# Gated cross-attention block on one core: scores ahead of the last tile's transposes, turns overlapped and unrolled

### What is the reference?

```python
# x (4, 1024, 256), ctx (4, 77, 256), 16 heads of 64, F = 1024
def xattn(q_in, ctx):
    q = (q_in @ Wq + bq).reshape(b, sq, 16, 64)
    k = (ctx @ Wk + bk).reshape(b, 77, 16, 64)
    v = (ctx @ Wv + bv).reshape(b, 77, 16, 64)
    attn = softmax(einsum('bqhd,bkhd->bhqk', q, k) / 8)
    out = einsum('bhqk,bkhd->bqhd', attn, v).reshape(b, sq, 1024) @ Wo + bo + q_in
    return layernorm(out, 1e-5) * ln_gamma + ln_beta
def ffn(u):                    # bit_linear: rows rounded to 127 steps of their maximum,
    h = bit_linear(u, w1)      # weights to -1, 0, 1 times their mean
    h = silu(depthwise_conv1d(h, conv_w, conv_b))   # 3 taps along the sequence
    return bit_linear(h, w2)
x = x + tanh(g_xattn) * xattn(layernorm(x), ctx)
x = x + tanh(g_ffn) * ffn(layernorm(x))
```

### What does the change do?

Every engine's stream is written out for the four batches, with no loop. In slot s TensorE issues the scores of tile s among the transposes of tile s - 1, and mixes tile s - 1 after them. The slots go on across the batches: the last tile of batch b is transposed and mixed in slot 0 of batch b + 1, the key folds of b + 1 are issued in slot 7 of b, and the value folds in slots 0 and 1. The hidden part of batch f runs in slots 2 to 5 of batch f + 1, and its scale, quantising and down projection in slots 0 and 1 of batch f + 2. x is loaded into x_rows, apart from the sum X; u has a buffer of its own. The rows xn and the scaling of y move from VectorE to GpSimd. The maximum over the hidden rows is taken in two halves. The down projection uses two banks, the folds of keys three. The diff is cut to its core.

```diff
+        x_rows = sb("x_rows", [P, NT, D])
+        u = sb("u", [P, NT, D])
+        tanh_buf = sb("tanh_buf", [P, S])
...
-        Z = sb("Z", [P, NF, S])
-        zmax = sb("zmax", [P, S])
+        Z = sb("Z", [P, NF + 1, S])
...
+    QUANT_DVE = [0, 1, 2, 3, 4, 5]
+    QUANT_POOL = [6, 7]
+    WIDEN = [0, 6, 1, 2, 7, 3, 4, 5]
+    SILU_POOL = [0, 2, 4, 6]
+    SILU_DVE = [1, 3, 5, 7]
...
-        down_banks = [pS[:, 0, :], pS[:, 1, :], pS[:, 2, :], pH[:, 0:BANK], pH[:, BANK:S]]
-        fold_banks = [pT[0][:, :], pT[1][:, :], pO[:, :], pS[:, 0, :], pS[:, 1, :], pS[:, 2, :]]
-        NB = len(fold_banks)
-        ND_BANKS = len(down_banks)
+        fold_banks = [pS[:, g, :] for g in range(3)]
+        down_banks = [pH[:, 0:BANK], pH[:, BANK:S]]
+        all_banks = fold_banks + [pT[0][:, :], pT[1][:, :], pO[:, :]] + down_banks
...
+            def load(b, h):
+                wait(sp, x1_ready, b - 1, halves[h].stop - 1, NT)
+                sp.wait_ge(x_in, 16 * (2 * b + h))
+                sp.dma_start(x_rows[:, halves[h], :], x_v[b, :, halves[h], :]).then_inc(x_in, 16)
+            def store(f, h):
+                wait(sp, res_done, f, halves[h].stop - 1, NT)
+                if f:
+                    sp.wait_ge(out_stored[h], 16 * f)
+                sp.dma_start(out_v[f, :, halves[h], :], X[:, f % 2, halves[h], :]).then_inc(out_stored[h], 16)
+            for b in range(B + 1):
+                if 1 <= b < B:
+                    load(b, 1)
+                if b >= 2:
+                    for h in range(2):
+                        store(b - 2, h)
+                if b + 1 < B:
+                    load(b + 1, 0)
+            for h in range(2):
+                store(B - 1, h)
...
+            def normalised_row(b, t):
+                last_use = {0: NX, 1: NX + 1, 2: NX + 2}.get(t, t)
+                if t < NX:
+                    wait(pool, y_ready, b - 1, last_use, NT)
+                else:
+                    wait(pool, y_ready, b, t - NX, NT)
+                pool.tensor_scalar(xn[:, t % NX, 1:1 + D], x_rows[:, t, :], mv[:, 0, t, 0:1], rstd[:, 0, t:t + 1],
+                                   ALU.subtract, ALU.mult).then_inc(xn_ready, 1)
...
+                pool.tensor_scalar(yt, yt, y_mv[:, t % 2, 0:1], y_rstd[:, t % 2, :], ALU.subtract, ALU.mult)\
+                    .then_inc(yn_ready, 1)
...
+            def first_slot(b):
+                exponent(b, 0, 0)
+                if b:
+                    p_copy(b - 1, NT - 1, 1)
+                x_high(b, 1)
+                exponent(b, 0, 1)
+                if b >= 2:
+                    scale_out(b - 2)
+                if b:
+                    p_copy(b - 1, NT - 1, 2)
+                    rounded_rows(b - 1, 0)
+                if b >= 2:
+                    widen(b - 2, WIDEN[0])
+                value_block(b, 3)
+                value_block(b, 4)
+                exponent(b, 0, 2)
+                value_block(b, 5)
+                value_block(b, 6)
+                if b >= 2:
+                    widen(b - 2, WIDEN[1])
+                value_block(b, 7)
+                if b >= 2:
+                    for n in range(2, 5):
+                        widen(b - 2, WIDEN[n])
+                value_rows(b, 8)
+                value_rows(b, 9)
+                if b >= 2:
+                    widen(b - 2, WIDEN[5])
+                    widen(b - 2, WIDEN[6])
+                p_copy(b, 0, 0)
+                if b >= 2:
+                    widen(b - 2, WIDEN[7])
...
+                c = slice(q * S // 4, (q + 1) * S // 4)
+                rows = slice(0, NF // 2) if half == 0 else slice(NF // 2, NF + 1)
+                nc.vector.tensor_reduce((tanh_buf if half else zmax)[:, c], Z[:, rows, c].rearrange("p j s -> p s j"), AX,
+                                        ALU.max, apply_absolute_value=True).then_inc(zmax_done, 1)
...
+            def first_slot(b):
+                softmax_max(b, 0, 0)
+                if b >= 2:
+                    hidden_scales(b - 2)
+                softmax_max(b, 0, 1)
+                if b:
+                    u_scales(b - 1, 0)
+                    row_stats(1, b - 1, NT - 2)
+                softmax_max(b, 0, 2)
+                softmax_reciprocal(b, 0, 0)
+                if b >= 2:
+                    quantise(b - 2, 0)
+                softmax_reciprocal(b, 0, 1)
+                x_low(b, 1)
+                if b >= 2:
+                    quantise(b - 2, 1)
+                for i in range(5):
+                    value_rows(b, i)
+                if b >= 2:
+                    quantise(b - 2, 2)
+                value_rows(b, 5)
+                softmax_reciprocal(b, 0, 2)
+                value_rows(b, 6)
+                if b:
+                    y_rows(b - 1, NT - 1)
+                value_rows(b, 7)
+                if b == 0:
+                    late_piece(0)
+            def second_slot(b):
+                softmax_max(b, 1, 0)
+                if b >= 2:
+                    for j in (3, 4, 5):
+                        quantise(b - 2, j)
+                softmax_max(b, 1, 1)
+                if b:
+                    row_stats(1, b - 1, NT - 1)
+                    row_variance(1, b - 1, 1)
+                softmax_max(b, 1, 2)
+                if b >= 2:
+                    result(b - 2, 0)
+                    result(b - 2, 1)
+                softmax_reciprocal(b, 1, 0)
+                if b >= 2:
+                    for t in (2, 3, 4):
+                        result(b - 2, t)
+                if b:
+                    u_scales(b - 1, 1)
+                if b >= 2:
+                    result(b - 2, 5)
+                softmax_reciprocal(b, 1, 1)
+                x_low(b, 2)
+                if b >= 2:
+                    result(b - 2, 6)
+                    result(b - 2, 7)
+                for t in range(NT // 2, NT):
+                    row_stats(0, b, t)
+                y_rows(b, 0)
+                if b:
+                    u_low(b - 1, 0)
+                    u_low(b - 1, 1)
+                if b == 0:
+                    late_piece(1)
...
-                for s in range(NT + TAIL_SLOTS):
-                    if attend:
-                        if s < NT:
-                            scores(s, 0)
-                            if feed and 1 <= s <= NF // 2:
-                                hidden(2 * s - 2)
-                            scores(s, 1)
-                        if 1 <= s <= NT:
-                            p_transposed(s - 1, 2)
-                        if 1 <= s < NT - 1:
-                            x_transposed(s + 1)
-                        if s < NT:
-                            scores(s, 2)
-                        if s == 0:
-                            fold_values()
-                    if feed:
-                        if not attend and 1 <= s <= NF // 2:
-                            hidden(2 * s - 1)
-                        if s == SCALE_AT + 1:
-                            scale_broadcast()
-                    if attend and 1 <= s <= NT:
-                        for c in range(3):
-                            mixed(s - 1, c)
-                            if c == 0 and feed and s <= NF // 2:
-                                hidden(2 * s - 1)
-                    if feed and s == SCALE_AT:
-                        hidden_max_transposed()
-                    if attend and s < NT:
-                        p_transposed(s, 0)
-                        p_transposed(s, 1)
-                    if feed:
-                        if not attend and s < NF // 2:
-                            hidden(2 * s)
...
-            turn(0, True, False, first=True)
-            with pe.Fori(1, B) as b:
-                turn(b, True, True)
-            turn(B, False, True)
...
+            def first_slot(b):
+                scores(b, 0, 0)
+                if b:
+                    p_transposed(b - 1, NT - 1, 0)
+                scores(b, 0, 1)
+                if b:
+                    p_transposed(b - 1, NT - 1, 1)
+                scores(b, 0, 2)
+                x_transposed(b, 1)
+                if b >= 2:
+                    scale_broadcast(b - 2)
+                if b:
+                    mixed(b - 1, NT - 1, 0)
+                    p_transposed(b - 1, NT - 1, 2)
+                    mixed(b - 1, NT - 1, 1)
+                values(b, 0)
+                if b:
+                    mixed(b - 1, NT - 1, 2)
+                for i in range(1, 7):
+                    values(b, i)
+            def second_slot(b):
+                scores(b, 1, 0)
+                for i in range(7, NKT):
+                    values(b, i)
+                p_transposed(b, 0, 0)
+                scores(b, 1, 1)
+                p_transposed(b, 0, 1)
+                scores(b, 1, 2)
+                x_transposed(b, 2)
+                mixed(b, 0, 0)
+                if b >= 2:
+                    for t in range(4):
+                        down(b - 2, t)
+                p_transposed(b, 0, 2)
```

(235 more changed lines are left out.)

1332 lines of the change are left out of this document (557 added, 775 removed).

### Where does the old version spend its time?

One profiled execution on the slowest core, in us unless ns is written; L12 is line 12 of the kernel. 1 busy time (PEld: TensorE's weight loads), 2 busy tenths in 40 slices (PEclk: granted clock), 3 DMA queues, 4 the chain that ended last, 5 costly groups with the idle time before them and its releaser, 6 DMA issues.

```text
span 675.4 us, 9923 instructions
## 1 busy us (share of the span) xinstructions
PE 538.1 (80%) x2671; PEld 445.3 (66%) x2671; DVE 478.3 (71%) x1028; ACT 421.4 (62%) x1498; POOL 313.1 (46%) x351
## 2 busy tenths in 40 slices
PE   4978987977899977876999976668999779647245
PEld 3666876866688865755788866556888658435123
DVE  1274577436578879857678788975678798758967
ACT  1356664656798842766798943558888636558314
POOL 2022447361347853752268843933367825830021
PEclk9979998997999977966999987888999988769667
DMA  7500000011000000120000000030000000010001
GB/s 271 184 2 1 0 2 0 2 57 37 1 1 0 1 1 0 33 95 32 0 0 0 0 0 32 0 126 1 0 0 1 0 0 1 11 52 0 0 0 63
DMA packets 14682, 17.10 MB, mean 25 GB/s; under 512 B 1490, under 2 KB 13609, under 8 KB 14633
## 3 DMA queue, kind: packets, MB, share of 16 engines
q1 hardware_dynamic: 14633, 16.60, 7.2%
HBM read 12.41 MB, written 4.19 MB: 25 GB/s over the span
## 4 chain that ended last, share of the span: by engine, by line
issue 32%; POOL 24%; PE 19%; DVE 16%; ACT 7%; DMA 1%; POOLq 1%; SPq 0%; DVEq 0%; ACTq 0%
POOL E L515 8%; PE pO L1394 4%; POOL zmax L501 4%; ACT E L675 4%; PE pS L1385 3%; POOL y L528 2%; POOL y L526 2%; POOL y_rstd L519 2%; DVE zmax L1070 2%; DVE Z L1091 2%; PE pH L1421 1%; POOL Z L493 1%; DVE Z L1052 1%; DVE Z L1044 1%; POOL X L531 1%
## 5 line engine op out<-in xcount | busy, mean ns | idle before, releaser
L675 ACT ACTIVATE E<-pS,smax 128x77 f32<-128x77 f32 x512 | 159.5, 370 | 37.1 <-DVE smax L980 37.0
L515 POOL TENSOR_TENSOR E<-E,srec 128x462 f32<-128x462 f32 (+1 forms) x96 | 87.8, 920 | 157.9 <-DVE srec L986 157.7
L1394 PE MATMUL pO<-vo_sb,pT_sb 128*128 128x256 f32 x640 | 145.3, 379 | 0.0
L1394 PEld LDWEIGHTS pO<-vo_sb,pT_sb 128*128 128x128 f32 x640 | 119.7, 190 | 15.3
L675 ACT ACTIVATION_READ_ACCUMULATOR E<-pS,smax 128x1 f32 x512 | 128.7, 252 | 0.0
L619 ACT ACTIVATE pT_sb<-pT 128x512 f32<-128x512 f32 (+1 forms) x96 | 50.3, 534 | 68.9 <-PE pT L1371 68.2
L1385 PE MATMUL pS<-qk_hi,xT_hi 128*128 128x462 f32 (+1 forms) x192 | 79.5, 417 | 3.4 <-DVE xT_lo L920 3.4
L980 DVE TENSOR_REDUCE smax<-pS 128x6 f32<-128x462 f32 (+1 forms) x96 | 55.5, 582 | 33.5 <-PE pS L1385 33.4
L1385 PE MATMUL pS<-qk_lo,xT_hi 128*128 128x462 f32 (+1 forms) x192 | 73.2, 385 | 0.0
L1371 PE MATMUL pT<-ident,E 128*128 128x128 f32 x320 | 54.3, 296 | 18.5 <-POOL E L515 17.5
L1371 PEld LDWEIGHTS pT<-ident,E 128*128 128x128 f32 x320 | 40.8, 151 | 32.4 <-POOL E L515 20.0
(11 more groups left out here) (196 smaller groups left out, 1102.5 us busy)
## 6 DMA issues: line engine op xcount, KB each, us to landing
X<-in_x SPq DMA_DIRECT2D x8, 512.0 KB, 3.5
out<-X SPq DMA_DIRECT2D x8, 512.0 KB, 2.9
E<-in_x SPq DMA_DIRECT2D x3, 512.0 KB, 4.5
Z<-in_L_xattn_Wk SPq DMA_DIRECT2D x1, 1024.0 KB, 5.8
Z<-in_L_xattn_Wv SPq DMA_DIRECT2D x1, 1024.0 KB, 6.6
Z<-in_L_xattn_Wq SPq DMA_DIRECT2D x1, 1024.0 KB, 8.8
wo_sb<-in_L_xattn_Wo SPq DMA_DIRECT2D x1, 1024.0 KB, 6.5
Z<-in_L_ffn_w SPq DMA_DIRECT2D x1, 1024.0 KB, 7.3
```

The source lines that it names most:

```text
L515: pool.tensor_tensor(e, e, r, ALU.mult).then_inc(probs_ready, 1)
L675: last = nc.scalar.activation(E[:, t % 2, h * NK:(h + 1) * NK], pS[:, g, at:at + NK], ACT.Exp, bias=smax[:, t % 2, h:h + 1], accum_out=ssu ...
L1394: last = nc.tensor.matmul(pO[:, 0:D], pT_sb[:, k0 + k, :], vo_sb[:, k0 + k, :], start=(k0 + k == 0), stop=(k0 + k == NKT - 1))
```

### How fast was the old version?

| what | value |
|---|---|
| time, median of 3 runs | 676.07 us (675.39 to 679.15) |
| the profiled execution's own time | 677.32 us |
| its span | 675.4 us |
| TensorE (PE) busy | 538.1 us, 80% |
| VectorE (DVE) busy | 478.3 us, 71% |
| ScalarE (ACT) busy | 421.4 us, 62% |
| GpSimd (POOL) busy | 313.1 us, 46% |
| mean granted TensorE clock | 0.886 |

### What happened to the run time?

The kernel now needs 4.7% less time.

The kernel took 645.37 us (median of 4 runs, 645.27 to 646.19) against 675.73 us: a ratio of 0.9532, interval 0.95 to 0.9564. That is 30.4 us less; 622 us was predicted, with a range of 598 to 654.

A forecast was written before the change was run, and what follows sets the result against it. The prediction took TensorE to set the pace in mid-turn and to starve around the turn's end. From 676 us it took 69 us for three turns and added 15 us for the drain: 622 us, range 598 to 654.

The forecast's parts named there:

- TensorE sets the pace in mid-turn and starves at the turn's end: TensorE busy all 10.00 us between 220 and 230 us, but only 13.93 of 20 us at 240 to 260.
- Two thirds of TensorE's idle time come back: In 220 to 360 us, 15 of TensorE's 22 us idle were to be regained.
- The clock rises to 0.95, worth 8 us a turn: In 220 to 360 us, TensorE's average clock rises from 0.88 to about 0.95, taking some 8 us off 118 busy.
- 23 us for each of three turns, 69 us: Less idle time and a higher clock together save 23 us in each of three turns, 69 us in all.
- VectorE's strictly ordered stream: VectorE, already busy 105.00 of 140 us, now mixes both chains in order, so not all idle time returns.
- 15 us more in the drain: At the kernel's end, the last batch but one's quantising and down projection, little covered, add about 15 us.
- The way to slower, a lock step in slots 0 and 1: In each turn's first two slots, five in-order streams wait in turn; turns stay 146 us, total 691 us; slower: chance 0.10.

### Why was the prediction right in direction and too large in size?

A turn (0 to 3) runs the attention of one batch, in slots 0 to 7, one for each tile; a slot is counted from the first maximum over the scores of its tile to that of the next tile.

**The main cause.** The change is faster because work of the next batch runs while the last tile of a batch and the feed-forward chain are finished. From slot 7 to the next slot 0 the kernel took 33.0, 44.9 and 42.2 us before and 16.0, 14.4 and 14.5 us after: 75.2 us less, part of it for work that now lies in the slots behind. With the last tile, the key folds and the next batch's first x put back between the turns it took 674.6 us against 645.4 us; with the scale, quantise and down chain alone put back there, 685.5 us; with both, 693.6 us. So either overlap, when taken away, costs about as much as the change gains or more. They are not to be added, for both fill the same gap: 29.2 + 40.1 us alone, 48.2 us together. With both taken away the kernel is 16.8 us slower than the one before it (676.8 us, measured beside it): the overlaps carry the whole gain, and the rest of the change costs time.

**TensorE sets the pace in mid-turn and starves at the turn's end: right.** Before the change it was busy for 12.76 of 12.80 us in slot 3 of turn 2, and for 33.47 of 44.92 us from slot 7 of turn 1 to the next turn. The Trainium skill says in "Perfetto Trace Analysis", section "Optimization Strategy", that where the most contended engine changes over time, interleaving the regimes may help. The traces agree: the turn's end had VectorE at 33.81 us and TensorE at 33.47 us of 44.92, neither of them full, and mixed with the next batch's work it now has TensorE at 13.08 us of 14.43. TensorE's two longest waits in those 44.92 us were for rows that VectorE writes (TensorE's waits from 268.06 to 312.98 us, before):

```profile
PE pT L1363 <- DVE xn L973: 5.0, 1, 5.0
PE pS L1513 <- DVE qT L1095: 4.6, 1, 4.6
```

**Two thirds of TensorE's idle time come back: too much.** It was to lose 15 of 22 us in the 140 us from 220 to 360 us. It lost 7 us in the same stretch (117.85 to 124.82 us busy), and 7.7 us over the whole kernel, where 45 us were forecast for three turns.

**The clock rises to 0.95, worth 8 us a turn: right, and a little low.** The granted clock went from 0.88 to 0.98 in 220 to 360 us, and from 0.91 to 0.99 in the 140 us after that. In slot 7 of turn 1, where TensorE had been idle for 11.5 us at a clock of 0.80, it is idle for 1.4 us at 1.00. Over the whole kernel TensorE's busy time fell from 538.1 to 514.8 us for nearly the same matmuls (2671 and 2663), while the mean granted clock rose from 0.886 to 0.926; busy time times clock is 477 us both times. So about three quarters of the 31.0 us that the span lost came as shorter busy time at a higher clock and one quarter as less idle time. The forecast had it the other way round, 8 us to 15 us.

**23 us for each of three turns, 69 us: this is the step that failed in size.** From the start to slot 7 of the last turn the kernel became 42.9 us faster: 2.4 in the setup (within what setups differ from trace to trace), 12.7, 26.6 and 14.4 in turns 0 to 2, less 13.2 us lost in turn 3. Only turn 1 gave what was counted. Two terms were missing.

- The down chain is not free under attention. Slots 0 and 1 together took 43.6 and 43.5 us in turns 2 and 3, where turn 1, without such a chain in it, took 33.2 us, and the kernel before 31.6 us. With the chain put back at the turn's end, these slots took 10.7 us less and the turn's end 30 us more.
- The slots that hold the hidden rows of the feed-forward part became slower, from 53.9 to about 60.5 us for slots 2 to 5, in three turns: 20 us in all. Making the normalised rows on VectorE again, and nothing else, took the kernel to 632.8 us; issuing only the row statistics later on VectorE took it to 638.2 us and slot 3 from 14.6 to 12.8 us. So the longer chain on GpSimd, which took over two steps of each row (1.22 us each), held up VectorE's in-order stream, and through it the PSUM banks that TensorE writes. It did so in two ways: in slot 3 of turn 2 VectorE waited 1.43 us for a row, and its silu took 2.65 us beside GpSimd's product, where it took 1.22 us before the change. With the normalised rows on VectorE the wait was 0.46 us and the silu still 2.66 us, and the slot fell from 14.57 to 13.57 us; with the later statistics both were gone (silu 1.35 us) and it fell to 12.85 us, against 12.80 us before the change. So of 1.77 us more in that slot about 1.0 us goes to the wait; that the rest is the longer silu fits these runs, but was not tested by itself. The prediction had named VectorE's strictly ordered stream as a risk but looked for the cause in its busy time. GpSimd, at 75 of 140 us before, was not priced, and it went to 106 us.

**15 us more in the drain: nearly right.** It grew by 11.9 us from slot 7 of the last turn to the end. 9.5 us of them lie ahead of the second hidden block of the last batch. There TensorE now waits 9.2 us in a row for the widened rows of the batch before, with no attention beside it (waits from 519 to 576 us, after):

```profile
PE pH L1523 <- ACT qT L760: 9.2, 1, 9.2
...
PE pH L1523 <- DVE X L1138: 4.9, 1, 4.9
```

**The way to slower, a lock step in slots 0 and 1 that leaves the turns at 146 us: it came in part.** Those slots lengthened by 12 us in two turns, and turns 1 and 2 still fell, from 149.1 to 122.5 us and from 145.6 to 131.2 us.

**Left open.** No kernel was run with the scores put back behind the transposes in the slots inside a turn. In turn 0, where no hidden rows are, slots 1 to 6 took 67.8 us before and 70.4 us after, so nothing there shows a gain from it away from the batch's end. Writing the loop out was not tried by itself. The moves to GpSimd were not all undone, and the later statistics and the normalised rows on VectorE were not tried together.

### What carries over to other kernels?

Cut the trace at one event that each tile has once, and compare slot by slot: an average over a stretch shows idle time, but not which of two chains will own it after the change. When two waits fill the same gap, their overlaps don't add; price the gap once, and add what the moved chain costs where it goes. Work moved to an engine with spare time is paid for by whoever waits for that engine in order, so place its consumers late in their streams, or leave the work where it was. Then look whether its operations collide with those of the engine that gave the work away: in this kernel one such collision doubled the time of an operation.

### What did the runs show of the hardware that was not expected?

Some operations of VectorE and GpSimd that overlap in time hold each other up. VectorE's silu, with two inputs in SBUF, took 1.21 to 1.22 us before the change, where GpSimd had nothing running when it began. After the change it took 2.65 us from 333.51 us, while GpSimd was in a 2.36 us product since 332.71 us. With the row statistics issued later on VectorE, one silu began at 329.37 us, ahead of GpSimd's product and 0.27 us before the end of a shorter GpSimd operation, and took 1.35 us; that product, begun at 329.60 us, took 3.34 us:

```profile
329.37 1.35 DVE L1096 SCALAR_TENSOR_TENSOR Z<-Z 128x1024 f32<-128x1024 f32 x1 [0.71 <-ACT Z L743]
```

```profile
329.60 3.34 POOL L509 TENSOR_TENSOR tanh_buf<-tanh_buf,Z 128x1024 f32<-128x1024 f32 x1
```

Whichever began first kept its pace, and the other was held until the first had ended. In the same kernel another silu began 0.12 us behind the product, and took 3.32 us:

```profile
358.47 3.32 DVE L1096 SCALAR_TENSOR_TENSOR Z<-Z 128x1024 f32<-128x1024 f32 x1 [0.19 <-ACT Z L743]
```

```profile
358.35 2.36 POOL L509 TENSOR_TENSOR tanh_buf<-tanh_buf,Z 128x1024 f32<-128x1024 f32 x1
```

Both late silus ended 1.08 to 1.09 us after GpSimd's product, though one had begun 0.80 us behind it and the other 0.12 us. In the seven traces after the change, every silu of VectorE that began while GpSimd was in an operation ended 1.08 to 1.09 us after the end of that operation, at lengths from 1.28 to 3.33 us. The other way round, the 3.34 us product ended 2.22 us after the silu that had begun ahead of it. VectorE's left tap, which reads one of its inputs from PSUM, took 1.27 to 1.28 us with a GpSimd operation beside it or without.

The row xn shows it too: 1.05 us on VectorE before the change, begun at 351.54 us behind GpSimd's normalisation of 351.40 us. With xn on VectorE again one began at 336.24 us, ahead of GpSimd's reciprocal root at 336.39 us, and took 0.41 us, while the root took 0.68 us, where in the kernel after it mostly takes 0.56. On GpSimd itself an xn row takes 1.22 us.

The Trainium skill states in "GPSIMD Engine Reference", section "Key points", that GpSimd shares its SBUF interfaces with VectorE, with contention for VectorE's instructions in a 2-port mode or with two SBUF inputs. The silu, with two SBUF inputs, agrees: 2.65 against 1.35 us.
